# A weight fold split between VectorE and ScalarE, with preparation steps at other units

**Profiler page.** The page is one execution under the profiler, slowest core; times in us unless marked ns, Lnnn a source line. Parts: engine busy times, 40 slices in busy tenths (PEclk is TensorE's granted clock), DMA queues, the critical chain, the costliest instruction groups (busy, mean ns, idle before and its releaser), DMA issues.

```text
span 449.9 us, 7859 instructions
## 1 busy us (share of the span) xinstructions
PE 425.4 (95%) x2820; PEld 366.5 (81%) x2820; DVE 317.9 (71%) x648; ACT 260.6 (58%) x474; POOL 269.0 (60%) x165
## 2 busy tenths in 40 slices
PE   6999999898999999999999976879999999999996
PEld 6774999798999999999999976545677877877774
DVE  4684888779778787767777657875666666666665
ACT  2374576466667676656766536946555555555552
POOL 1463768686778857776686605704456556556553
PEclk9999999899999999989999998999999999999999
DMA  7800000000000000000000031000000000000001
GB/s 244 212 1 1 2 0 1 2 0 2 2 0 1 1 0 3 1 1 0 1 2 0 1 144 45 3 0 1 0 23 1 23 23 0 23 20 3 23 2 47
DMA packets 8229, 9.74 MB, mean 22 GB/s; under 512 B 1516, under 2 KB 5612, under 8 KB 8196
## 3 DMA queue, kind: packets, MB, share of 16 engines
q1 hardware_dynamic: 8196, 9.29, 6.4%
HBM read 7.19 MB, written 2.10 MB: 21 GB/s over the span
## 4 chain that ended last, share of the span: by engine, by line
PE 84%; DVE 5%; issue 4%; ACT 2%; POOL 1%; DMA 1%; SPq 1%; DVEq 0%; POOLq 0%
PE bank L596 22%; PE bank L440 14%; PE bank L573 14%; PE bank L442 13%; PE bank L441 13%; PE bank L484 4%; PE bank L457 2%; DMA xs<-in_x 1%; PE bank L725 1%; PE bank L467 1%; PE bank L527 1%; PE bank L705 1%; DVE conv L881 1%; POOL tl L414 1%; POOL h2l L426 1%
## 5 line engine op out<-in xcount | busy, mean ns | idle before, releaser
L288 POOL TENSOR_TENSOR s_p<-hat 128x2048 f32<-128x2048 f32 x36 | 131.4, 3651 | 71.7 <-PE bank L573 64.4
L426 POOL TENSOR_TENSOR h2l<-h2f,h2h 128x512 fp32r<-128x512 f32 x63 | 81.5, 1295 | 70.5 <-ACT h2h L1301 70.4
L968 DVE TENSOR_TENSOR s_ql<-bank,s_qh 128x512 fp32r<-128x512 f32 x144 | 97.7, 687 | 24.2 <-ACT s_qh L1251 24.1
L1251 ACT CAST s_qh<-bank 128x512 fp32r<-128x512 f32 x144 | 84.6, 588 | 22.1 <-PE bank L573 22.0
L596 PE MATMUL bank<-s_qh,yh 128*128 128x256 f32 x288 | 93.6, 325 | 1.4 <-DVE sums_c L917 1.3
L573 PE MATMUL bank<-ident,s_p 128*128 128x128 f32 x576 | 87.0, 275 | 2.3 <-DVE s_ql L968 2.2
L596 PE MATMUL bank<-s_qh,yl 128*128 128x256 f32 x288 | 82.0, 285 | 0.0
L596 PE MATMUL bank<-s_ql,yh 128*128 128x256 f32 x288 | 81.6, 283 | 0.0
L1199 ACT CAST yh<-bank 128x384 fp32r<-128x384 f32 x96 | 45.9, 479 | 58.8 <-PE bank L442 58.5
L1105 DVE SCALAR_TENSOR_TENSOR h2f<-bank,nrm,wbc 128x512 f32<-128x512 f32 x64 | 47.9, 750 | 41.9 <-PE bank L442 40.5
L942 DVE TENSOR_TENSOR yl<-bank,yh 128x384 fp32r<-128x384 f32 x96 | 53.2, 556 | 33.4 <-ACT yh L1199 32.8
(11 more groups left out here) (150 smaller groups left out, 709.6 us busy)
## 6 DMA issues: line engine op xcount, KB each, us to landing
xs<-in_x SPq DMA_DIRECT2D x8, 256.0 KB, 5.4
xs<-in_x SPq DMA_DIRECT2D x4, 512.0 KB, 3.7
out<-xs SPq DMA_DIRECT2D x7, 256.0 KB, 2.0
wconv_s<-in_w_conv SPq DMA_DIRECT2D x1, 576.0 KB, 6.4
conv<-in_w SPq DMA_DIRECT2D x1, 512.0 KB, 6.8
conv<-in_w2t SPq DMA_DIRECT2D x1, 512.0 KB, 8.1
conv<-in_wo SPq DMA_DIRECT2D x1, 512.0 KB, 8.5
out<-xs SPq DMA_DIRECT2D x2, 128.0 KB, 1.9
```

Source lines behind the costliest of these rows:

```text
L288: return eng.tensor_tensor(s_p[:, u % 2, bands, :, :], h[:, :, 0:WIN].unsqueeze(3).to_broadcast([P, n, WIN, W]), h[:, :, WIN:HAT].unsqueez ...
L426: nc.gpsimd.tensor_tensor(h2l[:, e % 4, :], h2f[:, e % 4, :], f32(h2h[:, e % 4, :]), ALU.subtract).then_inc(h2_done, 1)
L968: nc.vector.tensor_tensor(s_ql[:, u % 2, part], bank[n % 3][:, :], f32(s_qh[:, u % 2, part]), ALU.subtract).then_inc(sq_lo, 1)
L1251: nc.scalar.copy(s_qh[:, u % 2, g * GROUP:(g + 1) * GROUP], bank[(4 * u + g) % 3][:, :]).then_inc(sq_hi, 1)
```

**Starting point.**

| | before |
|---|---|
| time, median of 3 | 450.2 us (449.83 to 453.47) |
| profiled execution: time, span | 451.71 us, 449.9 us |
| granted TensorE clock, mean | 0.988 |
| PE busy | 425.4 us (95%) |
| DVE busy | 317.9 us (71%) |
| ACT busy | 260.6 us (58%) |
| POOL busy | 269.0 us (60%) |
| share of the chain that ended last | PE 84%, DVE 5%, ACT 2% |
| s_ql on DVE (L968), yl on DVE (L942) | 687 ns, 556 ns each |
| s_qh on ACT (L1251), yh on ACT (L1199) | 588 ns, 479 ns each |

**Computes.**

```python
x = x + _L0_conv_ref(_ln_c(x), w_off, b_off, w_conv, gamma, beta)   # sampled by bilinear gather, 9 taps
t = _to_tokens(x)
t = t + _L0_ffn_ref(_ln_t(t), ...)

def _L0_ffn_ref(x, Wr, br, W1, b1, g1, be1, m1, v1, W2, b2, g2, be2, m2, v2, Wo, bo):
    w = softmax(mean(x, axis=0) @ Wr + br)
    h = relu(_bn(einsum('bfd,edh->bfeh', x, W1) + b1, g1, be1, m1, v1))
    h = relu(_bn(einsum('bfeh,ehk->bfek', h, W2) + b2, g2, be2, m2, v2))
    y = einsum('bfeh,ehd->bfed', h, Wo) + bo
    return einsum('bfed,fe->bfd', y, w)
```

**Change tried.** The fold's sum over a row stays on VectorE in quarter 1 of its unit; the scale and shift arrive from GpSimd already divided by 128 and signed, so two small VectorE operations in quarter 2 give the bias, and ScalarE writes the four folded experts in quarter 3. The steps run at units 3, 9, 12, 15, 18, 21, 27 and 30 instead of 6, 9, 12, 15, 18, 21, 24 and 27. The scaling of W2 goes from unit 3 to unit 13. An image cast of 32 rows becomes two of 16 rows, ahead of quarters 0 and 1.

```diff
@@ -108,8 +108,8 @@
 
 
 
-PREP = [6, 9, 12, 15, 18, 21, 24, 27]
-W2_SCALE = 3
+PREP = [3, 9, 12, 15, 18, 21, 27, 30]
+W2_SCALE = 13
 Y_AFTER = [[], [0, 1, 2, 3], [0, 1, 2, 3]]
 ACT_TENTS = [[0, 1], [1, 3], [1, 3]]
 
@@ -188,7 +188,7 @@
         br_s = sb("br_s", [P, E])
         wr_f = sb("wr_f", [P, E])
         vec_s = sb("vec_s", [P, NVEC, E])
-        nrm = sb("nrm", [P, 11, E])
+        nrm = sb("nrm", [P, 13, E])
         w1h, w1l = sb("w1h", [P, E * P], F32R), sb("w1l", [P, E * P], F32R)
         w2h, w2l = sb("w2h", [P, E * P], F32R), sb("w2l", [P, E * P], F32R)
         woh, wol = sb("woh", [P, E * P], F32R), sb("wol", [P, E * P], F32R)
@@ -259,6 +259,7 @@
             sem(n) for n in ("off_done", "off_copied", "off_turned", "off_read", "dist_done", "abs_done", "hat_done"))
         far_max, far_all, far_set = sem("far_max"), sem("far_all"), sem("far_set")
         prep_t, prep_v, prep_a, prep_sd, prep_read = (sem(n) for n in ("prep_t", "prep_v", "prep_a", "prep_sd", "prep_read"))
+        prep_fold, prep_w1 = sem("prep_fold"), sem("prep_w1")
         nrm_set, nrm_rec = sem("nrm_set"), sem("nrm_rec")
         sp_pool, t_done, sq_hi, sq_lo, y_done, y_hi, y_lo, s_part, s_done, conv_read, conv_c, conv_done = (
             sem(n) for n in ("sp_pool", "t_done", "sq_hi", "sq_lo", "y_done", "y_hi", "y_lo", "s_part",
@@ -368,6 +369,8 @@
                 nc.gpsimd.tensor_tensor(rows[:, :, 2, :], nrm[:, 7:9, :], vecs[:, :, BE1, :], ALU.add).then_inc(nrm_set, 1)
                 pool.wait_ge(nrm_set, 4)
                 nc.gpsimd.tensor_scalar(nrm[:, 6, :], nrm[:, 5, :], -1.0, None, ALU.mult).then_inc(nrm_set, 1)
+                nc.gpsimd.tensor_scalar(nrm[:, 11, :], nrm[:, 1, :], -1.0 / P, None, ALU.mult).then_inc(nrm_set, 1)
+                nc.gpsimd.tensor_scalar(nrm[:, 12, :], nrm[:, 2, :], 1.0 / P, None, ALU.mult).then_inc(nrm_set, 1)
 
             pool.wait_ge(s_wconv, 16)
             nc.gpsimd.tensor_copy(wch[:, :], wconv_s[:, :]).then_inc(wc_hi, 1)
@@ -519,7 +522,7 @@
                 if step < 6:
                     pe.wait_ge(s_w1, 16)
                     if step in (2, 3):
-                        pe.wait_ge(prep_read, step - 1)
+                        pe.wait_ge(prep_w1, step - 1)
                     if step >= 4:
                         pe.wait_ge(prep_a, 1)
                     for e in range(4):
@@ -530,14 +533,14 @@
                 elif step == 6:
                     pe.wait_ge(s_wo, 16)
                     pe.wait_ge(s_rt, 7 * 16)
-                    pe.wait_ge(nrm_set, 5)
+                    pe.wait_ge(nrm_set, 7)
                     for e in range(E):
                         nc.tensor.matmul(bank[BANK_PREP][:, e:e + 1], wo_f[:, e * P:(e + 1) * P], nrm[:, 5, e:e + 1],
                                          start=True, stop=True)
                     nc.tensor.matmul(bank[BANK_PREP][:, E:2 * E], centre[:, :], wr_f[:, :], start=True,
                                      stop=True).then_inc(prep_t, 1)
                 else:
-                    pe.wait_ge(prep_read, 7)
+                    pe.wait_ge(prep_read, 5)
                     pe.wait_ge(far_max, 1)
                     nc.tensor.transpose(bank[BANK_PREP][0:1, 2 * P:3 * P], far_p[:, 0:1], ident[:, :])
                     nc.tensor.transpose(bank[BANK_PREP][0:3 * E, P:2 * P], f32(cb3[:, :]), ident[:, :]).then_inc(prep_t, 1)
@@ -552,7 +555,11 @@
                 if m >= 6:
                     pe.wait_ge(y_lo, max(m - 1, NBLK) if m >= NBLK else {6: 4, 7: 5}[m])
                 if j % 2 == BANK_PREP - 3 and s - 1 in [u // 3 for u in PREP]:
-                    pe.wait_ge(prep_read, [u // 3 for u in PREP].index(s - 1) + 1)
+                    step = [u // 3 for u in PREP].index(s - 1) + 1
+                    if step < 3:
+                        pe.wait_ge(prep_w1, step)
+                    else:
+                        pe.wait_ge(prep_read, step - 2)
 
                 r = BR * j + ky - WRAP + (0 if j else H)
                 rows, cols = slice(r, r + BR), slice(ky * 3 * P, (ky + 1) * 3 * P)
@@ -676,7 +683,7 @@
                     last.then_inc(lg_done, 1)
 
             pe.wait_ge(wff, len(WFF))
-            pe.wait_ge(prep_read, 8)
+            pe.wait_ge(prep_read, 6)
             for n in range(NG):
                 if n < X2_DVE:
                     pe.wait_ge(x2_dve, n + 1)
@@ -816,12 +823,16 @@
                                         ln_rs[:, n % 4, :].unsqueeze(2).to_broadcast([P, TPG, P]),
                                         ALU.mult).then_inc(ln_xd, 1)
 
-            def image_hi(b):
-                dve.wait_ge(ln_out, GPI * (b + 1))
-                if b:
-                    dve.wait_ge(y_done, 3 * NBLK * b)
-                nc.vector.tensor_copy(xh[:, 0:H, :], xpad[:, b, 1:1 + H, 1:1 + W])
-                nc.vector.tensor_copy(xh[:, H:H + WRAP, :], xpad[:, b, 1:1 + WRAP, 1:1 + W]).then_inc(xh_done, 1)
+            def image_hi(b, part=None):
+                if part != 1:
+                    dve.wait_ge(ln_out, GPI * (b + 1))
+                    if b:
+                        dve.wait_ge(y_done, 3 * NBLK * b)
+                for n in range(2):
+                    if part in (None, n):
+                        nc.vector.tensor_copy(xh[:, n * H // 2:(n + 1) * H // 2, :], xpad[:, b, 1 + n * H // 2:1 + (n + 1) * H // 2, 1:1 + W])
+                if part != 0:
+                    nc.vector.tensor_copy(xh[:, H:H + WRAP, :], xpad[:, b, 1:1 + WRAP, 1:1 + W]).then_inc(xh_done, 1)
 
             def offsets(q):
 
@@ -867,20 +878,18 @@
                 ins.then_inc(prep_v, 1)
                 dve.wait_ge(prep_v, vs[0])
 
-            def prepare(step):
-                if step < 3:
+            def prepare(step, part):
+                es = slice(4 * (step - 1), 4 * step)
+                if step < 3 and part == 0:
                     dve.wait_ge(prep_t, step)
-                    dve.wait_ge(nrm_set, 5)
-                    es = slice(4 * (step - 1), 4 * step)
                     turned = bank[BANK_PREP][:, :].rearrange("p (e k) -> p e k", k=P)
-                    then_next(nc.vector.tensor_reduce(nrm[:, 7, es], turned, AX.X, ALU.add))
-                    then_next(nc.vector.tensor_tensor(nrm[:, 8, es], nrm[:, 7, es], nrm[:, 1, es], ALU.mult))
-                    then_next(nc.vector.tensor_tensor(nrm[:, 9, es], nrm[:, 2, es], nrm[:, 8, es], ALU.subtract))
-                    then_next(nc.vector.tensor_scalar(nrm[:, 8, es], nrm[:, 9, es], 1.0 / P, None, ALU.mult))
-                    for e in range(es.start, es.stop):
-                        last = nc.vector.tensor_scalar(w1_f[:, e * P:(e + 1) * P], turned[:, e - es.start, :], nrm[:, 1, e:e + 1],
-                                                       nrm[:, 8, e:e + 1], ALU.mult, ALU.add)
-                    last.then_inc(prep_read, 1)
+                    nc.vector.tensor_reduce(nrm[:, 7, es], turned, AX.X, ALU.add).then_inc(prep_v, 1)
+                    vs[0] += 1
+                elif step < 3:
+                    dve.wait_ge(prep_v, vs[0])
+                    dve.wait_ge(nrm_set, 7)
+                    then_next(nc.vector.tensor_tensor(nrm[:, 8, es], nrm[:, 7, es], nrm[:, 11, es], ALU.mult))
+                    nc.vector.tensor_tensor(nrm[:, 8, es], nrm[:, 8, es], nrm[:, 12, es], ALU.add).then_inc(prep_fold, 1)
                 elif step < 7:
                     dve.wait_ge(prep_t, step)
                     hi, low = (w1h, w1l) if step < 5 else (w2h, w2l)
@@ -950,11 +959,10 @@
             distances_dve(1)
             for u in range(UNITS):
                 b, k = divmod(u, TAPS)
-                if u + 1 < UNITS:
-                    if k == TAPS - 3 and b + 1 < B:
-                        image_hi(b + 1)
                 for g in range(4):
                     n = 4 * u + g
+                    if k == TAPS - 3 and b + 1 < B and g < 2:
+                        image_hi(b + 1, g)
                     if u == W2_SCALE and g == 1:
                         scale_w2()
                     if u == 2 and g == 0:
@@ -972,7 +980,9 @@
                     for m in y_blocks(u, g):
                         y_low(m)
                     if u in PREP and g == 1:
-                        prepare(PREP.index(u) + 1)
+                        prepare(PREP.index(u) + 1, 0)
+                    if u in PREP[:2] and g == 2:
+                        prepare(PREP.index(u) + 1, 1)
                     if b and k == 1 and g < GPI:
                         sums(b - 1, g)
                     if b and k == 1 and g >= GPI:
@@ -1240,6 +1250,13 @@
                 n = GPI * b + hf
                 nc.scalar.copy(conv[:, n * GROUP:(n + 1) * GROUP], bank[6 + hf][:, :]).then_inc(conv_read, 1)
 
+            def fold(step):
+                act.wait_ge(prep_fold, step)
+                for e in range(4 * (step - 1), 4 * step):
+                    last = nc.scalar.activation(w1_f[:, e * P:(e + 1) * P], bank[BANK_PREP][:, e % 4 * P:(e % 4 + 1) * P],
```

(5 more changed lines are left out.)

**Predicted.** TensorE was taken to set the time in the 36 units, so only its few gaps could be won: 450.2 - 3.9 (unit 6) - 1.2 (unit 9) + 0.3 (unit 13) = 445.4 us, range 442.8 to 448.6 us.

**After the run.** Slower: a run takes 1.8% more time than it did.

| | before | after |
|---|---|---|
| time, median of 10 runs each | 450.02 us (449.18 to 464.53) | 458.94 us (457.01 to 467.99) |
| ratio, 95% interval | | 1.0175 (1.0136 to 1.0213) |
| profiled execution: time, span | 451.71 us, 449.9 us | 460.31 us, 458.5 us |
| granted TensorE clock, mean | 0.988 | 0.974 |
| PE, DVE, ACT, POOL busy | 425.4, 317.9, 260.6, 269.0 us | 432.3, 319.8, 263.3, 269.4 us |

The account below looks back on a forecast made before the run.

Parts of the forecast that it names:

- what the change takes off VectorE: At the fold: four writes of 0.40 us leave VectorE in each step, and the first step leaves the image cast.
- its own way to a slower kernel: W2 scaling in unit 13, busier ScalarE in unit 9: TensorE waits, clock drops, about 453 us; chance of over 1% slower 0.06.
- Unit 6, 3.9 us back: Unit 6: TensorE's idle gaps of 1.20 and 1.02 us and clock losses of 1.24 and 0.48 us all come back.
- Unit 9, 1.2 us back: Unit 9: the copy of the old sums goes ahead, regaining about 1.2 of TensorE's 1.36 us idle time.
- ScalarE's lead covers its four writes of folded experts: Two units: ScalarE takes the writes, perhaps 1.2 us in each, which its lead should cover.
- Unit 13, 0.3 us lost to the scaling of W2: Unit 13: W2 scaling, 8 x 0.274 us or more, joins VectorE's existing work; 0.3 us loss allowed.
- The sixteen one-column matmuls, moved from unit 24, lose as much in unit 27: Seventh step, unit 24 to 27: the 1.7 us lost to the low clock behind these matmuls recurs, bringing no gain.

**Why the prediction was wrong.**

The prediction was 445.4 us, 1% faster. Measured were 458.94 us, 1.75% slower.

**The step that failed.** The prediction went from what the change takes off VectorE (the writes, and the fold's place beside the image cast) straight to TensorE's regained time. It gave no price to what stays on VectorE, two operations of 128x4 elements that the change puts in quarter 2. They were counted as nothing, and they are the main cause of the slowdown: each reads both operands from SBUF, and quarter 2 is when GpSimd has just started its 3.65 us product, the interpolation weights of a later unit. The first took 3.42 us in unit 3 and 2.98 us in unit 9, and ended within 0.03 us of the product. VectorE, ScalarE's four writes behind the bias, and at last TensorE's projection into the same PSUM bank all waited. TensorE stood idle 2.45 us and 3.1 us, its clock fell to a mean of 0.72 over the 6 us from 66 us and of 0.54 over the 6 us from 108 us, and the two places became 3.97 and 4.5 us longer than in the kernel before. With the two operations moved ahead of the product, and nothing else changed, they took 0.16 us each, and the kernel ran at 0.9961 of the time before (0.9921 to 1.0), where the change as made ran at 1.0175. With GpSimd's product held back until they were done, instead, they took 0.15 and 0.16 us, and the kernel ran at 1.0051.

The prediction had its own way to a slower kernel, about 453 us: two waits of TensorE of some 2 us, each followed by a low clock. Two such waits came, at much that price, but from another cause and at other places: none in unit 13, and the wait for ScalarE in unit 9 went with the late bias and not with ScalarE's load.

The Trainium skill, page SBUF — State Buffer, section Who interferes with whom, says that a VectorE instruction with two SBUF inputs contends with a GpSimd instruction that reads SBUF, and that the one that issues second blocks fully. By that rule the small operations wait out the product, and the traces agree: 3.42 us behind it, 0.16 us ahead of it.

The trace of before held the sign. Kernel before: VectorE's and GpSimd's timelines at unit 6, then the same three small operations in the list of instructions on the tile nrm (count, minimum/median/maximum ns, first and last start):

```profile
79.90 0.49 DVE L877 TENSOR_TENSOR nrm<-nrm 128x4 f32<-128x4 f32 x1
80.42 0.29 DVE L878 TENSOR_TENSOR nrm<-nrm 128x4 f32<-128x4 f32 x1
80.75 1.23 DVE L879 TENSOR_SCALAR nrm<-nrm 128x4 f32<-128x4 f32 x1
...
78.15 2.21 POOL L351 TENSOR_TENSOR xl<-xpad,xh 128x1024 fp32r<-128x1024 f32 x1 [0.79 <-DVE xh L824]
80.33 0.36 POOL L352 TENSOR_TENSOR xl<-xpad,xh 128x96 fp32r<-128x96 f32 x1
80.65 1.29 POOL L386 TENSOR_TENSOR wol<-conv,woh 128x512 fp32r<-128x512 f32 x1
...
L877 DVE TENSOR_TENSOR nrm<-nrm x2: 161/324/487, 79.9 to 101.8; 128x4 f32<-128x4 f32 x2
L878 DVE TENSOR_TENSOR nrm<-nrm x2: 161/226/291, 80.4 to 102.0; 128x4 f32<-128x4 f32 x2
L879 DVE TENSOR_SCALAR nrm<-nrm x2: 169/697/1225, 80.7 to 102.2; 128x4 f32<-128x4 f32 x2
```

In unit 6 the three small operations of the old fold, of the same size, took 0.49, 0.29 and 1.23 us, and in unit 9 only 0.16, 0.16 and 0.17 us. In unit 6 the first ended at 80.39 us and the third at 81.98 us; GpSimd's subtractions L351 and L386 beside them ended at 80.36 and 81.94 us. The third has only one tensor input, in SBUF, and was held all the same. The wide spread of one instruction's duration (161 to 487 ns, 169 to 1225 ns) stands in the same list as the durations from which the prediction took its prices.

**Unit 6, 3.9 us back: the stall is gone, but only some 2.9 us came back.** In the kernel before TensorE stood still in unit 6 and ran at a low clock afterwards. The size was right: by TensorE's timeline three quarters of a unit took 9.05 us there (from 79.96 us), and the next three 5.02 us. Between the starts of GpSimd's products for units 7 and 10, both released by TensorE, the kernel after is 3.56 us shorter. 0.68 us of that fits the four transposes that stand in unit 3 now, so about 2.9 us is the stall. Of the missing 1.0 us 0.59 us is a new wait, for the image.

**The image cast in halves: missed.** VectorE's cast of an image to its high part was split in two, and that was taken as free. In the kernel after TensorE waits 0.6 us twice, in units 6 and 24, for the low part of the image that GpSimd makes from it; the kernel before has no such wait. The first half of the cast, at unit 6, takes 1.74 us from 80.22 us, until GpSimd's product ends (81.68 us) and then some 0.3 us; the second, 0.41 us, comes only after one more subtraction of 0.68 us, so GpSimd gets the image later. Before, the whole cast was held too (2.03 us, against 0.68 us at the first image), but it then ran to its end at once. This is read from the timelines; no run has the cast in one piece again. With the small operations moved, these two waits are the only ones that TensorE has from 30 to 262 us.

**Unit 9, 1.2 us back: right once the small operations are out of the way.** The second half of the fold no longer holds back the copy of the old sums. With the small operations moved ahead of the product the stretch between GpSimd's products for units 11 and 13 became 1.54 us shorter than before; with the change as made it became 4.5 us longer.

**ScalarE's lead covers its four writes of folded experts: right, though they take 1.51 us in a unit, not 1.2.** With the small operations moved, the writes stay on ScalarE and TensorE never waits for them. With the writes given back to VectorE, and the small operations left where the change put them, the kernel was no faster (459.78 us, ratio 1.0178), and with the bias worked out on ScalarE as well it took 450.61 us (ratio 0.9959), with a single wait of 0.9 us.

**Unit 13, 0.3 us lost to the scaling of W2: too much.** TensorE has no wait there, and GpSimd's products for units 14 to 16 start 5.29 to 5.36 us later than in the kernel before, the product for unit 13 5.27 us.

**The sixteen one-column matmuls, moved from unit 24, lose as much in unit 27: right in the kernel after.** The kernel gained 2.7 us at unit 24 (with a new wait of 0.6 us for the image against it) and lost 3.5 us at unit 27, again with a low clock (0.93 and 0.79 over 6 us each). With the small operations moved the loss there was 1.9 us and the clock stayed at 1.00, so this fall is not tied to those matmuls alone.

**What stays open.** Of the 8.6 us in the two profiled spans 7.3 arise within the 36 units. The rest comes behind them, where the clock differs: over the 12 us that begin 15 us after the last product's start it was 0.72 and 1.00 before, 0.68 and 0.75 after. With the small operations moved the units gained 4.4 us in one trace, but the median gained only 0.4%. That kernel's ten runs have mean clocks from 0.959 to 0.996, and the two fastest have the highest; where the others lost it no trace shows.

**What to carry to other kernels.**

Before a VectorE operation that works in SBUF alone is moved, however small, find out what GpSimd does at the new place: its price is what is left of the GpSimd instruction running there, 3.4 us here instead of 0.16. With two operands in SBUF this was shown by moving it; a scaling and a cast with one SBUF input were held in the traces too (1.23 us and 1.74 us). Put it ahead of the point that releases GpSimd, or where one operand is in PSUM, or on ScalarE. A duration that spreads widely over equal instructions can be a wait in disguise: here the profile counted the wait as busy time.

**What the runs showed of the hardware that was not expected.**

A VectorE operation held by GpSimd shows as busy, not as idle: in the 6 us from 60 us, at unit 3, VectorE is busy for 5.58 us with five instructions. The loss is therefore in no list of VectorE's waits; it shows in ScalarE's wait for the bias and in TensorE's for the bank.

An idle stretch of TensorE of much the same size can be followed by a lower clock or not. In the kernel after one wait of 2.45 us at unit 3 was followed by a clock of 0.72. With the writes back on VectorE the wait there was longer, 2.79 us, and the clock stayed at 1.00, though at unit 9 of that run it fell to 0.72 after one of 3.45 us (windows of that kernel; columns: the window, us, then busy us and count of PE, PEld, DVE, ACT and POOL, granted clock, DMA share, GB/s), at unit 3 and then at unit 9:

```profile
60.00:66.00 6.00, 4.21 (x35) 3.96 (x34) 5.88 (x7) 3.46 (x6) 4.21 (x2) 1.00 0.00 0
66.00:72.00 6.00, 5.01 (x39) 4.92 (x40) 5.14 (x11) 2.90 (x6) 1.98 (x1) 1.00 0.00 0
...
102.00:108.00 6.00, 3.09 (x26) 2.85 (x24) 5.97 (x7) 2.40 (x5) 4.51 (x2) 1.00 0.00 0
108.00:114.00 6.00, 5.45 (x29) 5.35 (x30) 5.61 (x13) 2.09 (x4) 1.33 (x1) 0.72 0.02 4
```
